# Attention blocks 0 and 1 ahead of block 15, a second pair of banks for the products, and a block's sum and choice last in a step

## The chip, the cores and the metric

One core of a Trainium2 chip. The metric is the device time of one execution in microseconds, as the median of several runs. Five engines work side by side, each through its own list of instructions in order: TensorE (PE, with its weight loads as PEld), VectorE (DVE), ScalarE (ACT), GpSimd (POOL) and SyncE (SP), which issues most DMAs. They meet at semaphores. PSUM has eight banks of 512 fp32 values per partition; TensorE's results land there.

## The reference, cut to what matters

```python
x = L0_attn_in_features                                  # (1, 4096, 256), fp32
x = x + attention(layernorm(x))                          # one head, causal, d_k = 256
x = x + experts(layernorm(x))                            # 8 experts, each token goes to its best 2
# attention: softmax(Q K^T / 16, causal) V Wo^T
# experts: softmax(x Wg) -> top 2, weights normalised; relu(x W1 + b1) W2 + b2 for each, weighted and added
```

## The kernel before

The 4096 tokens are 32 tiles of 128, or 16 pairs. A block is one pair of query tiles (256 queries); by causality block b attends to pairs 0 to b. A unit is one block against one pair of keys, so block b has b + 1 units and there are 136 in all. For precision every matrix is split into a high and a low part, and each product is three matmuls (line 536).

Blocks run in the order 0, 1, 2, 15, 14, ..., 3 (`ORDER`, line 42); `k` counts places in that order and `BIG` is the place of block 15. The pairs of x are prepared while blocks 0 to 2 and the scores of block 15 run, in the order `SEQ`: 0, 1, 2, 15, 3, ..., 14.

The work is laid out in steps, and all five engines walk the same loop `for s in range(END)`, each with its own part (PE from line 714, ACT 933, DVE 1266, POOL 1529, SP 464). Lists of steps written by hand say what falls in which step (lines 77 to 105). Each engine does the items of a step in the order of its loop's body, and a later item waits for an earlier one on the same engine.

- Scores: unit u has its scores in `SC_STEP[u]` (`scores`, L582, matmuls at L537). ACT saves them to a slot of a ring of 21 slots (L854), DVE keeps a running maximum (L1053) and three steps ahead of the product subtracts the maximum (`shift`, L1079), ACT takes the exponential two steps ahead (L864) and the high part one step ahead (L870), DVE the low part (`p_low`, L1008 through the helper `low`).
- Products: unit u multiplies its probabilities by the values in `PV_STEP[u]` (`weigh_values`, L640 to L644), into banks 3 and 4 (`ps_o`). A block's first product waits until the sum of the block ahead has been read out (line 630):

```python
if i == 0:
    pe.wait_ge(logit_ready, k)
```

- A block's end: one step after its last product DVE forms the sum (`attention_out`, L1089 to L1098: the product divided by the row sum, plus the residual from DRAM), then the statistics for the second layernorm (`x1_statistics`, L1105), both ahead of everything else in that step, and one step later the choice of two experts (`choose`, L1121 to L1134). POOL makes the scale (`x1_scale`, L1473 to L1478) and masks (`masks`, L1485), ACT normalises the rows (`x2_normalise`, L877), PE counts places (`rank`, L652, bank 7), DVE computes slots (`slots`, L1143), and POOL writes the rows into the experts' regions in DRAM (`prepare_rows` from L1497, `scatter`, L1514, four DMAs). SP stores the sum and loads the residual of the block two places later, in the step `R_STEP` of the rank.
- Preparing a pair of x: DVE takes statistics (`x_statistics`, L1015 to L1019), POOL the scale (`x_scale`, L1440 to L1446), ACT normalises three steps later (L831), PE transposes (L554, bank 5), ACT and DVE split it (`xt_hi`, `xt_lo`), PE computes values (`values`, banks 6 and 7) and queries (`queries`, bank 5), ACT (L843, L844) and DVE (`v_lo`) split the values. A bank that several users share is passed on with `take` (line 545): the next user waits until the one before has been read out.

Steps 0 to 25 hold the preparation, the first three blocks' units and the first scores of block 15; its first product falls in step 26, and from there each step has one unit's product and mostly one unit's scores. The last step is 155. Weights of the experts are loaded and split in between (`w1_low`, `w2_low`). After place 12 (`TAB`) a first table says which expert rows are complete; SP then loads eight tiles of them in step 148, ahead of that step's other items. After the steps come 71 expert turns (`turn`, PE line 771: up, transposes, down), in which the last two blocks' choice, rank and scatter have their own turns (lines 153 to 155).

## Time and profile before

| what | value |
|---|---|
| median of three runs (784.42 to 788.86) | 785.13 us |
| the profiled execution | 790.41 us |
| its span, first to last instruction | 788.4 us |
| mean granted TensorE clock | 0.981 of full speed |
| busy: PE, DVE, ACT, POOL | 733.1, 563.0, 416.5, 298.9 us |

A row of a group or of a timeline says: engine, line of the kernel, operation, what it writes and what it reads, how many, then times; in brackets the idle time ahead of it on its engine and what ended that. Neighbouring instructions of one timeline overlap a little, so the distance of two starts is what an instruction costs in a row of them. In the busy slices each digit is tenths of a slice of 19.7 us. The granted clock is 1.00 at 2.4 GHz and 0.50 at 1.2 GHz; a value between is a mean over both. The chain of waits goes back from the last instruction to what released it, step by step; it runs through TensorE for 71% of the span.

### The profile page before, as it was taken

Reading aid. Unit: us, or ns where it says so; the run is one execution under the profiler, and the core shown is the slowest. Engines: PE = TensorE matmul, PEld = TensorE weight load, DVE = VectorE, ACT = ScalarE, POOL = GpSimd, SP = SyncE. Lnnn points to the kernel's source line nnn. Section 1 sums busy time; section 2 is a strip of 40 time slices with the busy share of each in tenths; the row PEclk is TensorE's granted clock in tenths of the full one; section 3 lists DMA queues with packets and bytes.
Section 4 is the critical chain, followed back from the end, with each engine's and each line's share of the span. In section 5 each row is a group of like instructions: output and inputs, shape, how many; then the busy total and the mean of one; then the engine's idle time right before and its main releaser. Section 6 shows DMA issues by size and latency. Waiting matters only on the chain.

```text
span 788.4 us, 18209 instructions
## 1 busy us (share of the span) xinstructions
PE 733.1 (93%) x5534; PEld 695.7 (88%) x5535; DVE 563.0 (71%) x1429; ACT 416.5 (53%) x837; POOL 298.9 (38%) x456
## 2 busy tenths in 40 slices
PE   6877689999999999999999998789999999999994
PEld 5867689999999999999999998679988889899894
DVE  3696546779787877787877878867757666666662
ACT  4465555666676666566766656634433333433332
POOL 6066520003223131322423443635656444344443
PEclk9999879999999999999999999999999999999998
DMA  9101100212322111111114121774545654545443
GB/s 293 55 20 63 55 28 28 81 56 79 118 80 73 41 41 42 41 54 56 42 57 172 55 95 41 218 238 62 92 73 100 125 81 76 80 69 79 73 70 41
DMA packets 49454, 63.98 MB, mean 81 GB/s; under 512 B 5088, under 2 KB 41696, under 8 KB 49120
## 3 DMA queue, kind: packets, MB, share of 16 engines
q1 hardware_dynamic: 33328, 39.36, 16.8%
q0 software_dynamic: 15232, 23.09, 15.6%
q8 instruction: 43, 0.70, 0.4%
q10 hardware_dynamic: 816, 0.53, 0.2%
q14 instruction: 35, 0.29, 0.1%
HBM read 34.63 MB, written 28.34 MB: 80 GB/s over the span
## 4 chain that ended last, share of the span: by engine, by line
PE 71%; DVE 11%; issue 5%; DMA 4%; POOL 4%; ACT 2%; SPq 1%; POOLq 1%; DVEq 0%; ACTq 0%
PE ps L537 44%; PE ps L640 7%; PE ps L644 7%; PE ps L642 7%; PE ps L762 3%; PE ps L607 2%; DMA out<-y_sb,xf 2%; DVE x L1094 2%; DVE pair_max L1053 1%; POOL xg_rows L1514 1%; DMA x<-in_L_attn_in_features 1%; DMA xg_rows<-start 1%; DVE ring L1079 1%; POOL out L1555 1%; DVE stat L1015 1%
## 5 line engine op out<-in xcount | busy, mean ns | idle before, releaser
L640 PE MATMUL ps<-v_hi,p_hi 128*128 128x266 f32 x528 | 156.9, 297 | 10.9 <-DVE ring_lo L1008 5.6
L1555 POOL DMA_INDIRECT out<-y_sb,xf x71 | 110.9, 1562 | 132.0 <-ACT y_sb L977 71.5
L537 PE MATMUL ps<-q_hi,xt_hi 128*128 128x256 f32 (+1 forms) x544 | 155.1, 285 | 0.0
L537 PE MATMUL ps<-q_lo,xt_hi 128*128 128x256 f32 (+1 forms) x544 | 154.7, 284 | 0.0
L537 PE MATMUL ps<-q_hi,xt_lo 128*128 128x256 f32 (+1 forms) x544 | 154.7, 284 | 0.0
L644 PE MATMUL ps<-v_hi,ring_lo 128*128 128x266 f32 x528 | 151.4, 287 | 0.0
L642 PE MATMUL ps<-v_lo,p_hi 128*128 128x264 f32 x528 | 150.8, 286 | 0.0
L1008 DVE TENSOR_TENSOR ring_lo<-ring,p_hi 128x512 fp32r<-128x512 f32 (+1 forms) x136 | 91.0, 669 | 41.9 <-ACT p_hi L870 41.6
L854 ACT COPY ring<-ps 128x512 f32<-128x512 f32 (+1 forms) x136 | 78.1, 574 | 77.4 <-PE ps L537 77.3
L640 PEld LDWEIGHTS ps<-v_hi,p_hi 128*128 128x128 f32 x528 | 100.2, 190 | 16.4 <-DVE ring_lo L1008 7.6
L537 PEld LDWEIGHTS ps<-q_lo,xt_hi 128*128 128x128 f32 x544 | 105.0, 193 | 0.0
L537 PEld LDWEIGHTS ps<-q_hi,xt_lo 128*128 128x128 f32 x544 | 104.9, 193 | 0.0
L537 PEld LDWEIGHTS ps<-q_hi,xt_hi 128*128 128x128 f32 x544 | 104.8, 193 | 0.0
L870 ACT CAST p_hi<-ring 128x512 fp32r<-128x512 f32 (+1 forms) x136 | 82.7, 608 | 35.8 <-PE ps L644 35.0
L642 PEld LDWEIGHTS ps<-v_lo,p_hi 128*128 128x128 f32 x528 | 101.0, 191 | 0.0
L968 ACT ACTIVATE ht_hi<-ps 128x512 fp32r<-128x512 f32 x71 | 42.5, 598 | 110.5 <-PE ps L762 110.4
L644 PEld LDWEIGHTS ps<-v_hi,ring_lo 128*128 128x128 f32 x528 | 100.3, 190 | 0.0
L1473 POOL TENSOR_SCALAR x_var<-mv 128x2 f32<-128x2 f32 x16 | 6.1, 383 | 227.6 <-DVE mv L1111 227.4
L537 PE MATMUL ps<-w_hi,ht_hi 128*128 x284 | 85.8, 302 | 0.1
L864 ACT ACTIVATE ring<-ring 128x512 f32<-128x512 f32 (+1 forms) x136 | 84.6, 622 | 1.6 <-DVE ring L1079 0.7
L1079 DVE TENSOR_TENSOR ring<-ring,max_all 128x512 f32<-128x512 f32 x120 | 82.1, 684 | 0.0
L1053 DVE TENSOR_TENSOR pair_max<-ring,pair_max 128x512 f32<-128x512 f32 x105 | 72.4, 689 | 12.4 <-ACT ring L854 11.1
(211 smaller groups left out, 1681.5 us busy)
## 6 DMA issues: line engine op xcount, KB each, us to landing
xf<-xg_rows SPq DMA_DIRECT2D x71, 130.0 KB, 2.5
w_lo<-in_L_ffn_W SPq DMA_DIRECT2D x16, 512.0 KB, 3.8
x<-in_L_attn_in_features SPq DMA_DIRECT2D x16, 256.0 KB, 2.7
out<-x SPq DMA_DIRECT2D x16, 256.0 KB, 2.2
ring<-in_L_attn_in_features SPq DMA_DIRECT2D x14, 256.0 KB, 6.9
w_hi_parts<-w_hi SPq DMA_DIRECT2D x4, 512.0 KB, 2.9
w_lo_parts<-w_lo SPq DMA_DIRECT2D x4, 512.0 KB, 3.9
b_sb<-in_L_ffn_b SPq DMA_DIRECT2D x1, 2048.0 KB, 8.4
```

Source lines behind the costliest of these rows:

```text
L537: ins = nc.tensor.matmul(dst, a, b, start=start and k == 0, stop=stop and k == n - 1, skip_group_check=not check)
L640: nc.tensor.matmul(ps_o[:, j], hi, v_hi[:, kt], start=i == 0 and n == 0, stop=False, skip_group_check=True)
L642: nc.tensor.matmul(ps_o[:, j, 0:VL], hi, v_lo[:, kt], start=False, stop=False, skip_group_check=True)
L644: ins = nc.tensor.matmul(ps_o[:, j], lo, v_hi[:, kt], start=False, stop=end, skip_group_check=True)
L854: copy(slot(u), ps_s[:, u % 2, 0:width(u)]).then_inc(scores_saved, 1)
L864: nc.scalar.activation(slot(u), slot(u), ACT.Exp, scale=SCALE).then_inc(exp_done, 1)
L870: copy(p_hi[:, u % 2, 0:width(u)], slot(u)).then_inc(p_hi_done, 1)
L968: nc.scalar.activation(ht_hi[:, u % 2].rearrange("p c n -> p (c n)"), f_h[:, u % 2], ACT.Relu).then_inc(ht_hi_done, 1)
L1008: return V.tensor_tensor(dst, src, high.bitcast(F32), ALU.subtract)
L1053: ins = V.tensor_tensor(pair_max[:], to3(slot(u), 2 * P), so_far, ALU.max)
L1079: ins = V.tensor_tensor(to3(slot(u), 2 * P), to3(slot(u), 2 * P), m, ALU.subtract)
L1555: G.indirect_dma_start(out=out, out_offset=bass.IndirectOffsetOnAxis(ap=xf[:, u, C_TOK:C_TOK + 1].bitcast(U32), axis=0), in_=y_sb[:, u], i ...
```

## The change

- Block 2 goes to the end of the order: 0, 1, 15, 14, ..., 2. `BIG` becomes 2, the pairs are prepared in the order 0, 1, 15, 2, ..., 14, and the last block has three units. Steps 3 and 4 have no scores; block 15 has its scores in steps 5 to 20 and its first product in step 25. There are 158 steps; the last scores fall in step 149. Statistics of x pairs start in step 2 and their transposes in step 6, one a step.
- From block 15 on, products of every other place go to banks 6 and 7, which are the values' until step 23; the first product of a block waits for the sum two places ahead. The ranks and the first table of places 2 to 13 move from bank 7 to bank 5, which the queries use.
- On DVE the sum, the statistics and the choice of a block come behind everything else of their step but the weights' low parts; the statistics come one step after the sum, and the choice in the same step as the statistics (blocks 0 and 1: sums in steps 6 and 9, statistics in 8 and 12, choices in 8 and 14). On PE the rank comes behind the products of its step (blocks 0 and 1: steps 11 and 16); slots, rows, scatter and the load of the residual come one step after it.
- The first table comes after place 11, the eight loads of expert rows in step 150, ahead of the residual of place 14. For the last units the ring takes slots 10 to 13 first.
- In the expert turns rank, normalising, slots and scatter of the last block come one turn later; PE waits ahead of them for the slots of place 13, and for the last logits ahead of the second transpose of turn 1; ACT writes out three rounds by hand instead of two.

The diff, cut to its core ("k" for "b" and indices of the new lists are left out in several places):

```diff
@@ -25,7 +25,7 @@
-TAB = 12
+TAB = 11
 NA = 40
...
@@ -39,10 +39,10 @@
-ORDER = (0, 1, 2) + tuple(range(NP2 - 1, 2, -1))
+ORDER = (0, 1) + tuple(range(NP2 - 1, 1, -1))
 BIG = ORDER.index(NP2 - 1)
-SEQ = (0, 1, 2, NP2 - 1) + tuple(range(3, NP2 - 1))
+SEQ = (0, 1, NP2 - 1) + tuple(range(2, NP2 - 1))
 AT = {p: j for j, p in enumerate(SEQ)}
...
@@ -67,14 +67,15 @@
+    scores = [u if PLACE[u] < BIG else u + 2 for u in range(NU)]
     products = []
     for u in range(NU):
         k = PLACE[u]
         if k <= BIG:
-            products.append(max(last(k) + LEAD, products[-1] + 1 if products else 0))
+            products.append(max(scores[last(k)] + LEAD, products[-1] + 1 if products else 0))
         else:
             products.append(products[-1] + 1)
-    scores = list(range(NU))
     for u in reversed(range(last(BIG) + 1, NU)):
...
@@ -90,19 +91,23 @@
-T_STEP = [None, None, 0, 3] + [p + 5 for p in range(3, NP2 - 1)]
-V_STEP = [None, 1, 3, 6, 9, 11, 12, 14, 15, 16, 18, 19, 20, 21, 22, 24]
+T_STEP = [None, None, 0] + [p + 4 for p in range(2, NP2 - 1)]
+V_STEP = [None, 1, 3, 8, 9, 10, 11, 13, 14, 15, 16, 18, 19, 20, 21, 23]
 X_STEP = [None] * 4 + [s - 5 for s in T_STEP[4:]]
-Q_STEP = [None, None, 2, 5, 21] + [SC_STEP[first(k - 1)] + 1 for k in range(BIG + 2, NP2)]
 MAX_STEP = [PV_STEP[first(k)] - 4 for k in range(NP2)]
 OUT_STEP = [PV_STEP[last(k)] + 1 for k in range(NP2 - 1)]
-STAT_STEP = OUT_STEP[:NP2 - 2]
-X2_STEP = [s + 1 for s in STAT_STEP]
-L_STEP = [s + 1 for s in STAT_STEP]
-R_STEP = [s + 3 for s in STAT_STEP]
+STAT_STEP = [8, 12] + [s + 1 for s in OUT_STEP[BIG:NP2 - 2]]
+L_STEP = [8, 14] + [s + 1 for s in OUT_STEP[BIG:NP2 - 2]]
+X2_STEP = [10, 15] + [s + 2 for s in OUT_STEP[BIG:NP2 - 2]]
+R_STEP = [11, 16] + [s + 3 for s in OUT_STEP[BIG:NP2 - 2]]
 COPY_STEP = R_STEP[TAB] + 3
+Q_STEP = [None, None, 2, 20] + [next(s for s in range(SC_STEP[first(k - 1)] + 1, STEPS) if s - 1 not in R_STEP)
+                                for k in range(BIG + 2, NP2)]
+assert all(Q_STEP[k] < SC_STEP[first(k)] - 1 for k in range(BIG + 2, NP2))
...
@@ -112,7 +117,9 @@
     for u in range(NU):
-        k = max(k for k in range(SLOTS) if free[k] <= SC_STEP[u] and (holder[k] is None or free[k] < SC_STEP[u]))
+        ready = [k for k in range(SLOTS) if free[k] <= SC_STEP[u] and (holder[k] is None or free[k] < SC_STEP[u])]
+        k = max(ready, key=lambda k: (NU - 17 <= u < NU - 5 and k in range(10, 14), k))
         slot.append(k)
...
@@ -146,13 +153,13 @@
 assert all(a < b for jobs in (W1_STEP, W2_STEP) for a, b in zip(jobs, jobs[1:]))
-assert W1_STEP[-1] + W1_WAIT < END and W2_STEP[-1] + W2_WAIT + 1 < END and R_STEP[-1] < END
+assert W1_STEP[-1] + W1_WAIT < END and W2_STEP[-1] + W2_WAIT + 1 < END and R_STEP[-1] + 1 < END
 ROW_STEP = max(COPY_STEP, SC_STEP[-1]) + 1
 ROWS_STEP = STEPS - 4
 CHOOSE_TURN, MASK_TURN, STATS_TURN, SCALE_TURN = (3, 12), (2, 11), (4, 9), (4, 10)
-RANK_TURN, NORM_TURN, SLOTS_TURN, SCATTER_TURN = (6, 15), (7, 15), (8, 16), (9, 17)
-TAB_TURN, TAB_PS_TURN, TAB_COPY_TURN = 17, 22, 23
+RANK_TURN, NORM_TURN, SLOTS_TURN, SCATTER_TURN = (6, 16), (7, 16), (8, 17), (9, 18)
+TAB_TURN, TAB_PS_TURN, TAB_COPY_TURN = 18, 22, 23
 OPEN = 3
...
@@ -288,12 +295,18 @@
         ps = es.enter_context(nc.psum_tensor("ps", [P, 8, 512], F32))
-        ps_s, ps_m, ps_o = ps[:, 0:2, :], ps[:, 2, :], ps[:, 3:5, 0:VW]
+        ps_s, ps_m = ps[:, 0:2, :], ps[:, 2, :]
+        ps_o = [ps[:, 6:8, 0:VW] if k > BIG and (k - BIG) % 2 else ps[:, 3:5, 0:VW] for k in range(NP2)]
         ps_x, ps_v, ps_r = ps[:, 5, :], ps[:, 6:8, 0:WW], ps[:, 7, :]
-        ps_rank = ps_r[:, 4 * P - 2 * E:4 * P]
-        ps_count = ps_r[:, 4 * P - 4 * E:4 * P - 3 * E]
-        ps_tab, ps_word = ps_r[:, 0:3 * P].rearrange("p (k t) -> p k t", t=P), ps_r[:, 3 * P:3 * P + FR + 1]
+        ps_table = [ps[:, 5, :], ps_r]
+        in_x = [BIG <= k < NP2 - 2 for k in range(NP2)]
+        rank_bank = [ps[:, 5, :] if x else ps_r for x in in_x]
+        ps_rank = [r[:, 4 * P - 2 * E:4 * P] for r in rank_bank]
+        ps_count = [r[:, 4 * P - 4 * E:4 * P - 3 * E] for r in (rank_bank[TAB], rank_bank[NP2 - 1])]
+        ps_tab = [r[:, 0:3 * P].rearrange("p (k t) -> p k t", t=P) for r in ps_table]
+        ps_word = [r[:, 3 * P:3 * P + FR + 1] for r in ps_table]
         f_x, f_h, f_y = ps[:, 2, 0:D], ps[:, 5:7, :], ps[:, 3:5, 0:D]
...
@@ -487,7 +500,7 @@
                         load_rows(u, u)
-                for k in at_step(R_STEP, s):
+                for k in at_step(R_STEP, s - 1):
                     if k + 2 < NP2:
...
@@ -627,7 +640,11 @@
                 if i == 0:
-                    pe.wait_ge(logit_ready, k)
+                    pe.wait_ge(logit_ready, k if k <= BIG else k - 1)
+                    if k == BIG + 1:
+                        pe.wait_ge(v_done, NP2)
+                        pe.wait_ge(slots_ready, BIG)
                 pe.wait_ge(p_done, u + 1)
...
@@ -637,36 +654,36 @@
                         end = i == b and n == len(parts) - 1
-                        nc.tensor.matmul(ps_o[:, j], hi, v_hi[:, kt], start=i == 0 and n == 0, stop=False,
+                        nc.tensor.matmul(ps_o[k][:, j], hi, v_hi[:, kt], start=i == 0 and n == 0, stop=False,
...
-            def rank(b):
-                pe.wait_ge(hot_ready, b + 1)
-                take(r_bank, (slots_ready, b + 1))
+            def rank(k):
+                pe.wait_ge(hot_ready, k + 1)
+                take(x_bank if in_x[k] else r_bank, (slots_ready, k + 1))
...
@@ -716,10 +733,6 @@
                     queries(p)
-                for b in at_step(R_STEP, s):
-                    if b == TAB:
-                        count_rows(b)
-                    rank(b)
                 if s == COPY_STEP:
...
@@ -733,6 +746,10 @@
                     weigh_values(PV_AT[s])
+                for k in at_step(R_STEP, s):
+                    if k == TAB:
+                        count_rows(0, k)
+                    rank(k)
                 if s == ROWS_STEP:
...
@@ -756,6 +773,9 @@
                 pe.wait_ge(h_done, t + 1)
+                if isinstance(t, int) and t == 1:
+                    pe.wait_ge(logit_ready, NP2)
                 if not (isinstance(t, int) and t < 2):
...
@@ -763,6 +783,9 @@
+            pe.wait_ge(slots_ready, NP2 - 2)
+            if x_bank[0] is not None:
+                pe.wait_ge(*x_bank[0])
             pe.wait_ge(scores_saved, NU)
...
@@ -989,9 +1012,10 @@
                 turn(u, u)
-            for u in range(FU):
-                turn(FU + u, u)
-            with act.Fori(2, FR) as r:
+            for r in range(1, OPEN):
+                for u in range(FU):
+                    turn(r * FU + u, u)
+            with act.Fori(OPEN, FR) as r:
                 for u in range(FU):
...
@@ -1264,22 +1288,16 @@
             for s in range(END):
-                for b in at_step(OUT_STEP, s):
-                    attention_out(b)
-                for b in at_step(STAT_STEP, s):
-                    x1_statistics(b)
-                for p in at_step(V_STEP, s):
-                    v_low(p)
-                for p in at_step(Q_STEP, s):
-                    q_low(p)
-                for b in at_step(L_STEP, s):
-                    choose(b)
-                for b in at_step(R_STEP, s):
-                    slots(b)
-                    if b == TAB:
+                for k in at_step(R_STEP, s - 1):
+                    slots(k)
+                    if k == TAB:
                         first_table()
                 if s == COPY_STEP:
                     copy_tables(0)
+                for j in at_step(V_STEP, s):
+                    v_low(j)
+                for k in at_step(Q_STEP, s):
+                    q_low(k)
                 for k in at_step(MAX_STEP, s):
...
@@ -1294,6 +1312,12 @@
                     x_statistics(j)
+                for k in at_step(OUT_STEP, s):
+                    attention_out(k)
+                for k in at_step(STAT_STEP, s):
+                    x1_statistics(k)
+                for k in at_step(L_STEP, s):
+                    choose(k)
                 for n in at_step(W1_STEP, s - W1_WAIT):
...
@@ -1537,7 +1561,7 @@
                     x_scale(j)
-                for b in at_step(R_STEP, s):
+                for b in at_step(R_STEP, s - 1):
                     prepare_rows(b)
```

## Rows read from the trace of the kernel before

**Rows 1.** The page: busy time of TensorE, and the granted clock in 40 slices.

```profile
PE 733.1 (93%) x5534; PEld 695.7 (88%) x5535; DVE 563.0 (71%) x1429; ACT 416.5 (53%) x837; POOL 298.9 (38%) x456
...
PEclk9999879999999999999999999999999999999998
```

**Rows 2.** Windows: busy PE, PEld, DVE, ACT, POOL (instructions), granted clock, DMA share, GB/s.

```profile
137.20:470.00 332.80, 330.22 (x2718) 326.75 (x2717) 266.41 (x587) 214.92 (x394) 89.89 (x141) 1.00 0.21 69
470.00:519.90 49.90, 41.82 (x329) 39.32 (x328) 41.19 (x120) 30.44 (x58) 27.11 (x42) 1.00 0.49 150
...
21.30:137.20 115.90, 93.65 (x698) 90.07 (x697) 72.82 (x209) 61.90 (x147) 42.90 (x108) 0.91 0.13 42
```

**Rows 3.** Finer windows, the same columns.

```profile
93.00:96.00 3.00, 0.00 (x0) 0.00 (x0) 0.00 (x0) 1.43 (x5) 2.47 (x8) 0.97 0.13 44
...
105.00:108.00 3.00, 3.00 (x16) 3.00 (x16) 0.69 (x1) 1.08 (x3) 1.90 (x6) 0.50 0.04 17
...
140.00:160.00 20.00, 20.00 (x168) 20.00 (x167) 14.85 (x23) 12.95 (x22) 0.00 (x0) 1.00 0.22 80
```

**Rows 4.** Waits of TensorE from 20 to 140 us: total, times, longest.

```profile
PE ps L537 <- DVE v_lo L1008: 7.0, 3, 6.1
```

**Rows 5.** Timeline of VectorE from 34 to 70 us: start, duration, instruction.

```profile
34.27 0.42 DVE L1061 TENSOR_TENSOR block_max<-pair_max 128x256 f32<-128x256 f32 x1
...
37.35 0.74 DVE L1015 BATCH_NORM_STATS2 stat<-ring 128x6 f32<-128x256 f32 x2
...
38.41 0.56 DVE L1008 TENSOR_TENSOR ring_lo<-ring,p_hi 128x384 fp32r<-128x384 f32 x1
...
44.66 0.88 DVE L1094 SCALAR_TENSOR_TENSOR x<-ps,inv_sum,x 128x256 f32<-128x256 f32 x2
...
46.73 0.68 DVE L1008 TENSOR_TENSOR v_lo<-ps,v_hi 128x528 fp32r<-128x528 f32 x1
...
67.47 0.24 DVE L1121 MAX8 top<-logit 128x8 f32<-128x8 f32 x2 [2.78 <-POOL rows L1505]
...
69.01 0.68 DVE L1008 TENSOR_TENSOR ring_lo<-ring,p_hi 128x512 fp32r<-128x512 f32 x1
69.61 0.73 DVE L1053 TENSOR_TENSOR pair_max<-ring,pair_max 128x512 f32<-128x512 f32 x1
```

**Rows 6.** Timeline of POOL from 85 to 93 us.

```profile
85.53 0.20 POOL L1497 TENSOR_TENSOR rows<-ex,den 128x2 f32<-128x2 f32 x1
...
92.93 0.24 POOL L1473 TENSOR_SCALAR x_var<-mv 128x2 f32<-128x2 f32 x1
```

**Rows 7.** Timeline of ScalarE at 94 us.

```profile
94.57 1.09 ACT L877 ACTIVATE rows<-x,x_bias,x_rstd 128x256 f32<-128x256 f32 x2 [5.42 <-POOL x_bias L1478]
```

**Rows 8.** Timeline of VectorE from 116 to 120 us.

```profile
116.34 0.71 DVE L1008 TENSOR_TENSOR v_lo<-ps,v_hi 128x528 fp32r<-128x528 f32 x1 [1.18 <-ACT v_hi L844]
...
119.92 0.71 DVE L1008 TENSOR_TENSOR v_lo<-ps,v_hi 128x528 fp32r<-128x528 f32 x1 [1.18 <-ACT v_hi L844]
```

**Rows 9.** Timeline of TensorE: the first product of block 15.

```profile
137.20 0.29 PE L640 MATMUL ps<-v_hi,p_hi 128*128 128x266 f32 x1
```

**Rows 10.** Waits of TensorE from 470 to 523 us: total, times, longest.

```profile
PE ps L640 <- DVE logit L1098: 4.1, 3, 1.6
PE ps L640 <- DVE ring_lo L1008: 3.6, 7, 1.3
```

**Rows 11.** Timeline of SP's queue from 504 to 514 us.

```profile
504.13 8.36 SPq L454 DMA_DIRECT2D xf<-xg_rows  x8
...
513.06 0.40 SPq L408 DMA_DIRECT2D x<-in_L_attn_in_features  x1
```

**Rows 12.** Timeline of VectorE: the last block's sum.

```profile
521.08 0.88 DVE L1094 SCALAR_TENSOR_TENSOR x<-ps,inv_sum,x 128x256 f32<-128x256 f32 x2 [1.01 <-DMA x<-in_L_attn_in_features]
```

**Rows 13.** The page's DMA issues: count, KB each, median us to landing.

```profile
x<-in_L_attn_in_features SPq DMA_DIRECT2D x16, 256.0 KB, 2.7
```

**Rows 14.** Waits of TensorE from 555 to 600 us.

```profile
PE ps L660 <- POOL cums L1490: 1.8, 1, 1.8
```

More of the change, by code:

```diff
@@ new lines, in rank, with count_rows @@
+                nc.tensor.matmul(ps_rank[k], ones_h[:], flat(base_row), start=False, stop=False)
+                nc.tensor.matmul(ps_rank[k], ones_h[:], flat(cums), start=False, stop=True).then_inc(rank_ps, 1)
+            def count_rows(n, k):
+                pe.wait_ge(hot_ready, k + 1)
+                take(x_bank if in_x[k] else r_bank, None)
+                nc.tensor.matmul(ps_count[n], ones_h[:], base_row[:, 0], start=True, stop=False)
+                nc.tensor.matmul(ps_count[n], ones_h[:], cums[:, 1], start=False, stop=False)
+                nc.tensor.matmul(ps_count[n], ones_h[:], mask[:, 1], start=False, stop=True).then_inc(counts_ps, 1)
@@ L664, in spread_tables @@
             def spread_tables(n):
                 pe.wait_ge(tab_c_ready, n + 1)
-                take(r_bank, (tab_ready, n + 1))
+                take(r_bank if n else x_bank, (tab_ready, n + 1))
                 for k in range(3):
-                    nc.tensor.transpose(ps_tab[:, k], tab_c[:, k:k + 1].to_broadcast([P, P]), ident[:])
-                nc.tensor.matmul(ps_word, tab_cb[:].to_broadcast([P, P]), word_of[:], start=True, stop=True
+                    nc.tensor.transpose(ps_tab[n][:, k], tab_c[:, k:k + 1].to_broadcast([P, P]), ident[:])
@@ L670, in spread_tables @@
+                nc.tensor.matmul(ps_word[n], tab_cb[:].to_broadcast([P, P]), word_of[:], start=True, stop=True
                                  ).then_inc(tab_ps, 1)
@@ L1088, in attention_out @@
                 dve.wait_ge(pv_done, last(k) + 1)
-                V.reciprocal(inv_sum[:], ps_o[:, :, VL:VL + 1]).then_inc(inv_done, 1)
+                V.reciprocal(inv_sum[:], ps_o[k][:, :, VL:VL + 1]).then_inc(inv_done, 1)
                 dve.wait_ge(inv_done, k + 1)
```

32 lines of the change are left out of this document (12 added, 20 removed).

## The prediction

> **What bounds the kernel now.** I read the busy slices first. TensorE is busy for 93% of the span, at the full clock nearly everywhere, but not in the fifth and sixth of forty slices [rows 1]. So I cut the time ahead of the expert turns into three stages: the start up to the first product of block 15, the steps in which scores and products alternate, and the last blocks [rows 2]. In the second stage TensorE is busy for 330.2 of 332.8 us: only less work can shorten it. In the start it is busy for 93.65 of 115.9 us at a mean granted clock of 0.91. So 22 us are idle and about 10 us (0.09 of 115.9) of speed are lost: a good quarter of that stage. From 470 to 519.9 it idles for 8.1 us.
>
> Fine windows of the start show how the loss arises: TensorE does nothing from 93 to 96 us, and nine microseconds later it is busy all the time at 0.50, which is 1.2 instead of 2.4 GHz [rows 3]. The list of waits says that it then waited 6.1 us for the low half of one pair of values [rows 4]. Three orders of work lead there. VectorE writes a block's sum and statistics ahead of that step's low values: from 44.66 to 46.73 us nothing else runs on it; later it stands 2.78 us ahead of a choice, waiting for POOL's rows [rows 5]. POOL spends 7.4 us on preparing and scattering one block's rows, and the next block's statistics queue behind that [rows 6]. ScalarE waits 5.42 us for those statistics, with normalising, values and scores queued behind [rows 7]. So the start is bound by three queues in the wrong order, not by an engine.
>
> **The change, part by part.**
>
> *The start.* Block 2 leaves it, and the sum, statistics and choice of blocks 0 and 1 go to the end of steps, spread over steps 6 to 16. I walk VectorE's new list with present spacings: 0.60 us from a low probability to the maximum behind it, and the same for a shift, a low xt or a low value; 1.06 us for the statistics of a pair of x; 2.1 us for a block's sum with its statistics (with the reciprocal about 1.35 and 1.05); 1.5 us for a choice [rows 5]. Up to the maximum of block 1, at 34.7 us, nothing moves. Steps 2 to 5 then hold four pairs' statistics (4.2 us) and seven other pieces, some of them narrower (3.5 us, an estimate): 42.4. Steps 6 to 11 hold 18 regular pieces (10.7), six statistics (6.4), two sums (2.7), one block's statistics and choice (2.5), and about 0.7 us of hand-offs: 65.4. Slots of block 0 take 0.6, and TensorE starts the values of step 13 at 66.0.
>
> From there TensorE is the bound: a step with values, scores and a transpose takes 3.58 us, as low values now follow each other at 116.34 and 119.92 [rows 8]. Other steps go by matmuls, 168 in 20 us or 0.119 us each [rows 3]. Steps 13 to 16 take 14.3 us, step 17 (no values) 1.9, step 18 3.6, 19 3.0, 20 (with queries) 4.5, 21 and 22 3.2 each, 23 3.0, and 24 and 25 up to the first product 2.9: 105.6.
>
> Two additions. The rank of block 1, now last in step 16, needs masks from POOL, which come behind block 0's scatter. From VectorE's statistics of block 1 at 69.3: 1.6 us for the scale, as between POOL's 92.93 and ScalarE's 94.57 [rows 6, 7], 1.7 for a pair of x, 7.4 for rows and scatter, 1.7, and 1 for masks, so 82.7 against 80.3: 2.4 us, and another 1 us of hand-offs: 109. Gaps of some 2 us remain around steps 4, 7 and 16; the present start lost 10 us of speed to larger ones, and I take a fifth: 2 us. The first product of block 15 stands at 137.20 now [rows 9]; I put it at 111: **26 us gained**. Bounds: 33 (the bare sum, with 1.4 us of hand-offs fewer) and 10.1, the gain if nothing goes but block 2's own matmuls (below). I stay near the upper bound because each stall above has its cause removed by name.
>
> *Block 2 at the end.* Everything that it issues comes back behind the others: three score units, three product units, queries and transposes, 85 matmuls or 10.1 us, on a TensorE that has no idle time in the second stage. On VectorE it brings nine pieces of 0.6, and its maxima, queries, sum, statistics, choice and slots, together 11.6. VectorE is the tighter one there: after 470 TensorE waits 3.6 us for low probabilities and 4.1 for logits [rows 10]. I take **11 us lost**, between 10.1 and 11.6.
>
> *Alternating banks.* A block's first product no longer waits for the sum of the block ahead, only for the one before that. All three such waits lie after 470 [rows 10]; in the second stage there is none to win. Where they go, the low probability is late next, because VectorE has the same work to do either way. I take nothing; bounds are a gain of 4.1 and nothing. The Trainium skill (Perfetto Trace Analysis, section Optimizing Tensor Performance, Matmuls) asks that independent groups rotate through banks, so that draining one overlaps the next. By that rule the 4.1 us would be won and the sum would be 767 us.
>
> *The order at the end of a step.* Between 137 and 470 this is free: TensorE idles there for 2.6 us in all [rows 2], and a later sum delays only its own store and rows. The rank behind the products costs nothing: VectorE, whose slots wait for it, has then to wait for ScalarE's high probabilities in any case, and they for the same products. If that cover goes, the slots' 0.6 us delay one low probability for each block.
>
> *SP's queue.* Residual loads move one step back, and the eight loads of expert rows stand ahead of the last two instead of the last one. These eight occupy SP for 8.36 us, and the residual behind them left at 513.06 [rows 11]; the last sum started at 521.08, having waited 1.01 us for it [rows 12]. Now block 3's residual leaves about 8 us before the last product ends and is wanted some 2 us later, and block 2's can leave only after the store of block 3's sum, with 2.3 us of work left to cover it. At 2.7 us (the median of such loads [rows 13]) to 8 us of flight each stalls for 0 to 6 us, and the last low probability and all expert turns stand behind. I take 4.5 in place of 1.0: **3.5 lost**; bounds a gain of 1.0 and a loss of 10.
>
> *Expert turns.* The rank of the last block moves from turn 15 to 16, one turn of 3.5 us. It now waits 1.8 us for POOL's masks [rows 14]. I take 1.8 and a little for the clock dip behind: **2.5 gained**; bounds 3.5 and nothing. The waits added ahead of the turns (slots of block 4, the last logits) are met: VectorE does both before it adds the first bias.
>
> **Sum.** -26 + 11 + 3.5 - 2.5 = -14. The profiled execution took 790.41 us, 5.3 more than the median of three, 785.13; taking the difference off the median gives **771 us** (776.4 on the profiled one). About 0.5%, 4 us, is what can be told from no change here.
>
> **Rivals.**
> - *The start's waits move.* POOL's scatter still lasts 7.4 us, and the x pairs of blocks 14 and 15 and block 1's masks pass it. If it holds the transposes too, half of the gain goes: 784 at worst, 778 at its middle. Against it: normalising comes three steps after the statistics, about 10 us. Chance 0.14.
> - *The last residuals fly long.* Two flights of 8 us, each with a cover of about 2: 7.5 more than I take, 778. For it: the last one did take 8 us. Chance 0.12.
> - *The start is better than the walk* (bare sum, 33 us) and the logit waits are won: 760. Chance 0.08.
> - *Slower: the clock stays low in the start.* Gaps remain, and what follows a gap can run at 1.2 GHz, as now from 96 to 109 us. With TensorE the bound from step 13 on, every two microseconds at 1.2 GHz cost one. The change turns a loss once the first product comes later than 125.2, that is with 28 us at the lower level in addition to the 4 of my sum; at 36 us, most of the time from step 13 on, the result is 789. Against it: the present start, with far larger gaps, has some 21 us of it. The Trainium skill (TensorE: Matmul & The Clock Gate, section HAM oscillation) says that idle gaps between bursts throttle the array again, so that each burst starts cold; today's start agrees, with 0.50 after the empty window. Chance 0.06.
>
> **How the numbers follow.** The forecast keeps 0.60 and spans 764 to 778. Rivals one and two reach up to 784, and I take the range to 780; down to 761 it takes in most of the better case. Left out are the slow case, half of the better one and the worst of rivals one and two, together under 0.2. Faster by over 0.5% (below 781): 0.60 + 0.08 and most of the first two rivals, 0.85. Within: 0.09. Slower: 0.06.
>
> **What would show it.** Right: the first product of block 15 near 111; no wait of ScalarE for block statistics in the start; no wait for logits; the span from that product to the first expert turn 382.5 + 14.5 = 397 us; a wait of VectorE's last two sums for residuals of 1 to 4 us each; no wait of the last rank. The prediction is wrong if the first product comes after 120, if the clock in the start falls below 0.9, or if the last residuals cost over 8 us or nothing.

## The result and the profile after

The changed kernel takes **782.37 us** (median of 8 runs, 780.72 to 783.31) against 785.82 (8 runs, 784.42 to 789.43): a ratio of 0.9947, 95% interval 0.9926 to 0.9969. It is faster by 0.5%, not by the 1.8% of the forecast, and outside the range of 761 to 780.

I cut every execution below at the same two instants: the first product of block 15, and the first matmul of the expert turns. This gives a **start**, a **stretch** of attention, and the **expert turns**. First the page of the changed kernel (TensorE's busy time and slices, and the granted clock), as in [rows 1]:

```profile
PE 729.0 (94%) x5534; PEld 692.8 (89%) x5535; DVE 563.2 (72%) x1429; ACT 416.6 (53%) x837; POOL 293.0 (38%) x456
...
PE   6889899999999999999999998679999999999994
...
PEclk9989999999999999999999999889999999999998
```

The low clock of the fifth and sixth slices [rows 1] is gone (a short dip is left in the third). A new one has come in the 26th and 27th, the end of attention, where TensorE is also busy for 0.6 and 0.7 of the time. The windows, with the columns of [rows 2], cut at the two instants:

```profile
21.30:111.64 90.34, 79.06 (x612) 75.73 (x611) 62.06 (x173) 55.28 (x132) 36.06 (x92) 0.96 0.13 41
111.64:510.27 398.63, 382.98 (x3132) 377.84 (x3130) 317.73 (x742) 251.87 (x466) 114.73 (x194) 0.99 0.24 79
510.27:530.00 19.73, 14.84 (x80) 12.25 (x79) 10.17 (x35) 4.24 (x9) 5.82 (x7) 0.91 0.49 146
530.00:779.60 249.60, 237.75 (x1638) 214.37 (x1636) 164.90 (x456) 95.63 (x211) 122.96 (x102) 0.99 0.49 80
```

The first product stands at 111.64, not at 137.20 [rows 9]. The stretch behind it grew from 382.50 to 398.63, and in the first 20 us of the expert turns TensorE does 80 matmuls. The kernel before, cut in the same way (this execution and a second one, spoken of below), does 106 there:

```profile
137.20:519.70 382.50, 371.84 (x3043) 365.86 (x3042) 307.59 (x706) 245.36 (x451) 117.00 (x182) 1.00 0.25 80
...
519.70:539.40 19.70, 16.95 (x106) 14.33 (x105) 13.66 (x46) 5.91 (x13) 4.97 (x7) 1.00 0.53 152
```

```profile
133.52:516.01 382.49, 371.79 (x3043) 365.90 (x3042) 307.51 (x706) 245.51 (x451) 117.01 (x182) 1.00 0.25 80
```

Of the 16.1 us by which the stretch grew, 11.1 are busy time of TensorE, with 89 matmuls more, and 5.0 are idle time. What it stood idle for is in two lists of waits of the changed kernel, TensorE's from 110 to 550 us and ScalarE's from 111 to 511 (of ScalarE's the one group that grew much):

```profile
PE ps L657 <- DVE ring_lo L1032: 14.8, 17, 2.8
PE ps L550 <- DMA w_lo<-w_lo_parts: 2.9, 1, 2.9
...
```

```profile
ACT rows L900 <- POOL x_bias L1502: 25.5, 12, 5.0
```

The waits for logits of [rows 10] are gone. The waits for low weights (ring_lo) went from 5.1 us in nine to 14.8 in seventeen. ScalarE's wait for POOL's scale and bias, 1.9 us in two ahead of the change, is 25.5 us in twelve. One place shows both; here are VectorE, ScalarE, POOL and TensorE near 500 us:

```profile
495.76 0.74 DVE L1129 BATCH_NORM_STATS2 stat<-x 128x6 f32<-128x256 f32 x2
496.63 0.25 DVE L1135 BATCH_NORM_AGGREGATE mv<-stat 128x2 f32<-128x6 f32 x2
496.86 0.24 DVE L1145 MAX8 top<-logit 128x8 f32<-128x8 f32 x2
...
498.06 1.22 DVE L1032 TENSOR_TENSOR w_lo<-w_lo,w_hi 128x1024 fp32r<-128x1024 f32 x1
499.20 0.68 DVE L1032 TENSOR_TENSOR ring_lo<-ring,p_hi 128x512 fp32r<-128x512 f32 x1
499.80 0.68 DVE L1103 TENSOR_TENSOR ring<-ring,max_all 128x512 f32<-128x512 f32 x1
503.27 0.56 DVE L1032 TENSOR_TENSOR ring_lo<-ring,p_hi 128x384 fp32r<-128x384 f32 x1 [2.79 <-ACT p_hi L893]
```

```profile
501.38 1.09 ACT L900 ACTIVATE rows<-x,x_bias,x_rstd 128x256 f32<-128x256 f32 x2 [4.98 <-POOL x_bias L1502]
...
502.75 0.49 ACT L893 CAST p_hi<-ring 128x384 fp32r<-128x384 f32 x1
```

```profile
497.75 0.97 POOL L1538 DMA_INDIRECT xg_rows<-rows,slot_i  x1 [0.30 <-issue]
498.79 0.58 POOL L1497 TENSOR_SCALAR x_var<-mv 128x2 f32<-128x2 f32 x1
```

```profile
499.94 0.39 PE L657 MATMUL ps<-v_hi,p_hi 128*128 128x266 f32 x1 [2.83 <-DVE ring_lo L1032]
...
503.98 0.56 PE L657 MATMUL ps<-v_hi,p_hi 128*128 128x266 f32 x1 [1.01 <-DVE ring_lo L1032]
...
521.49 0.38 PE L550 MATMUL ps<-w_hi,ht_hi 128*128 x1 [2.92 <-DMA w_lo<-w_lo_parts]
```

VectorE does statistics, choice and an expert weight in one row, 3.4 us (495.76 to 499.20), and only then the low weight that TensorE waits for. ScalarE stands 4.98 us ahead of its normalised copy, since POOL begins the scale only behind a scatter, at 498.79, and the next high weight (502.75) stands behind that copy. The products from 503.98 run at half clock (granted 0.50 from 504 to 508 us, which is 1.2 GHz): 0.22 us from one start to the next up to 508.09, where 0.12 is usual. A last piece: the expert weights come back late (521.49).

### The profile page after: what moved, and what is told of

It is laid out like the page before. It is cut to its first block, busy times and chain, and to the rows that moved or that the text cites. A ratio compares the mean times of both kernels' runs of the same rounds, so it can differ in the third digit from the quotient of the medians.

```text
span 779.6 us, 18190 instructions
## 1 busy us (share of the span) xinstructions
PE 729.0 (94%) x5534; PEld 692.8 (89%) x5535; DVE 563.2 (72%) x1429; ACT 416.6 (53%) x837; POOL 293.0 (38%) x456
## 4 chain that ended last, share of the span: by engine, by line
PE 63%; DVE 13%; POOL 7%; issue 7%; DMA 5%; ACT 3%; POOLq 1%; DVEq 0%; SPq 0%; ACTq 0%
PE ps L550 40%; PE ps L657 6%; PE ps L661 5%; PE ps L659 5%; PE ps L782 3%; DVE pair_max L1077 2%; POOL xg_rows L1538 2%; PE ps L620 2%; DVE ring_lo L1032 2%; DVE ring L1103 1%; DMA out<-y_sb,xf 1%; DMA xf<-xg_rows 1%; DVE x L1118 1%; DVE stat L1129 1%; POOL x_rstd L1500 1%
## 5 line engine op out<-in xcount | busy, mean ns | idle before, releaser
L1497 POOL TENSOR_SCALAR x_var<-mv 128x2 f32<-128x2 f32 x16 | 4.2, 260 | 247.5 <-DVE mv L1135 247.3
L1538 POOL DMA_INDIRECT xg_rows<-rows,slot_i x64 | 70.5, 1102 | 27.6 <-issue 14.3
```

The lines of the kernel that those rows point to most:

```text
L1538: G.indirect_dma_start(out=xg, out_offset=bass.IndirectOffsetOnAxis(ap=slot_i[:, j, c:c + 1].bitcast(U32), axis=0), in_=rows[:, j, :], in_ ...
```

## The experiments

The table holds the three spans of every profiled execution, and for timed kernels the median and the ratio to the kernel before in the same call. The median of the kernel before differs by up to 1.3 us between the calls, so medians of two calls are compared no finer than that.

| kernel | first product | stretch | expert turns | median | ratio (95%) |
|---|---|---|---|---|---|
| before, three executions | 137.20, 133.52, 137.46 | 382.50, 382.49, 382.46 | 268.7, 266.5, 266.5 | 785.8 to 787.1 | 1 |
| changed | 111.64 | 398.63 | 269.3 | 782.37 | 0.9947 (0.9926 to 0.9969) |
| e1 copy later | 113.19 | 396.55 | 270.1 | 781.08 | 0.9914 (0.9883 to 0.9944) |
| e2 fetch first | 114.11 | 398.60 | 268.9 | 781.60 | 0.9928 (0.9900 to 0.9956) |
| e3 one ahead | 112.47 | 442.07 | 264.9 | 822.01 | 1.0454 (1.0417 to 1.0490) |
| e5 order first | 113.35 | 398.77 | 269.3 | 783.62 | 0.9971 (0.9954 to 0.9989) |
| e6 start alone | 113.97 | 403.49 | 269.3 | 786.88 | 1.0003 (0.9985 to 1.0021) |
| e7 start's order undone | 117.56 | 398.21 | 271.4 | 789.48 | 1.0047 (1.0030 to 1.0064) |
| e8 sum first | 110.52 | 397.51 | 267.1 | 777.68 | 0.9892 (0.9875 to 0.9910) |
| e9 sum first, copy later | 111.01 | 396.20 | 268.1 | 777.32 | 0.9901 (0.9876 to 0.9926) |
| e10 block 2 early | 130.12 | 385.61 | 267.7 | 785.41 | 0.9994 (0.9968 to 1.0020) |
| e12 tail spread | 112.18 | 394.17 | 265.3 | 774.78 | 0.9873 (0.9847 to 0.9898) |
| e13 early, mended | 130.22 | 379.27 | 267.7 | 780.49 | 0.9928 (0.9902 to 0.9953) |
| e14 mended, one ahead | 114.04 | 398.93 | 266.6 | 780.66 | 0.9939 (0.9914 to 0.9963) |
| e15 tail alone | 111.22 | 397.41 | 269.8 | 779.66 | 0.9924 (0.9897 to 0.9950) |
| e16 residual first | 113.90 | 391.93 | 267.0 | 774.56 | 0.9861 (0.9832 to 0.9891) |

**The kernel before, twice more (e4, e11).** Unchanged, profiled at 784.47 and 788.44 us.

> The kernel before, unchanged, profiled once more. Its first profiled execution was 790.41 us, 4.6 above the median of its runs. My theory: a part of the 25.6 us by which the first product of the last block came earlier in the changed kernel belongs to that one execution; here the first product comes at 132 to 135 us in place of 137.2 with the stretch from there to the first expert turn again 382 to 383 us. The rival: the slower part of that execution lay behind the start; then the first product comes at 136.5 to 137.5 us and the stretch behind it takes some 378 us.

> The kernel before, profiled a third time: how much its start and its expert turns vary by themselves (137.2 and 133.5 us to the first product of block 15, 268.7 and 266.5 us from the first expert turn to the end). I expect a first product at 132 to 137 us and the same 382.5 us behind it.

The first product came at 133.52, inside the 132 to 135, and at 137.46, just above the 132 to 137. The stretch repeats to 0.04 us; the start moves by 4 us and the expert turns by 2. So a start needs several looks (the twelve kernels with the new start and block 2 last average 112.6, from 110.5 to 114.1; the three of before 136.1), and a stretch needs fewer. Those three stretches have no half clock in them. For the changed kernel, which has, e7 below gives a second look, as its code is the same from block 15 on: 398.21 against 398.63.

**ScalarE's copy a step later (e1).**

```
-X2_STEP = [10, 15] + [s + 2 for s in OUT_STEP[BIG:NP2 - 2]]
+X2_STEP = [10, 15] + [s + 3 for s in OUT_STEP[BIG:NP2 - 2]]
```

> The changed kernel, with ScalarE's normalised copy of a block (x2_normalise) asked for three steps after the block's sum in place of two, for the blocks behind the first two. My theory: with the statistics at a step's end, ScalarE reaches that copy before POOL's scale and bias of the block are done, stands there up to 5.0 us with the next high part of the weights behind it, VectorE waits for that part, and TensorE for the ring. Then ScalarE's waits for POOL's x_bias fall from 25.5 us (12 times) to under 8, TensorE's waits for ring_lo from 14.8 us to some 6, and the time by 4 to 8 us against the changed kernel (774 to 778). The rival: VectorE's own end-of-step lump (statistics and choice ahead of the next low part) is what the ring waits for; then ScalarE's waits fall all the same, but the ring's stay at 12 or more and the time within 1.5 us.

ScalarE's waits for POOL fell from 25.5 us to 1.3, as both theories said. TensorE's waits for low weights fell only to 12.1 and the stretch by 2.1: the rival was nearer. The most striking row was mostly not the one on the path.

**The expert weights fetched ahead of the scatter (e2).** POOL issues both places' fetches straight behind its last step, and the third last block's rows after them.

> The changed kernel, with POOL's four transfers of the parked expert weights issued straight behind its last step, ahead of the scale and the scatter of the third last block. My theory: TensorE's new wait of 2.92 us for the low weights at the head of the first expert turns (521.5 us) is there because these four issues stand behind that scatter (507.2 to 512.6); moved ahead of it the wait goes, and the time falls by 2 to 4 us. The rival: the transfers can't start earlier than the products that read the parked room allow, or the expert turns wait for the last blocks' rows instead; then another wait takes its place at 521 to 525 us and the time stays within 1 us.

The rival again: the wait for the weights went, and another stood in its place. VectorE's last sum waited for its residual, and TensorE for the first bias behind that sum:

```profile
516.08 0.88 DVE L1118 SCALAR_TENSOR_TENSOR x<-ps,inv_sum,x 128x256 f32<-128x256 f32 x2 [3.00 <-DMA x<-in_L_attn_in_features]
```

```profile
518.24 1.12 PE L782 MATMUL ps<-ident,h_sb 128*128 128x128 f32 x4 [3.98 <-DVE h_sb L1334]
```

**The early release undone (e3).**

```
-                    pe.wait_ge(logit_ready, k if k <= BIG else k - 1)
+                    pe.wait_ge(logit_ready, k)
```

> The changed kernel, with TensorE waiting for the logits to be copied out one product ahead, as in the kernel before, while the products still alternate between the two places. My theory: the copy ran ahead of TensorE nearly everywhere, so the early release is worth little: some 3 to 6 us of waits for the logits come back in the trace, the waits for ring_lo fall by about as much, and the time moves by less than 1.5 us. The rival: the alternate banks earned their whole 4.1 us of the kernel before's waits; then it is slower by 3 to 5 us.

Both theories fell; it cost 40 us. The waits of TensorE in that kernel from 110 to 550 us:

```profile
PE ps L657 <- DVE logit L1122: 40.1, 13, 4.2
PE ps L657 <- DVE ring_lo L1032: 3.9, 4, 2.1
```

Thirteen blocks, thirteen waits of 3.1 us in the mean. The stretch is longer by 43.4 us:

```profile
112.47:554.54 442.07, 398.06 (x3131) 393.44 (x3130) 320.35 (x742) 252.64 (x466) 115.91 (x198) 0.95 0.22 72
```

Against the changed kernel's window, 28.4 us of that are idle time, since waits for low weights went as those for logits came, and 15.1 are busy time at a lower granted clock. With the sum last in VectorE's step, it comes behind the next low weight, the shift and the maximum, and TensorE stands until then. So the order and the alternating banks are one change, not two: the order is affordable only with the release a block later.

**The order undone, then the release as well (e5, e6).** In e5 behind the start:

```
             for s in range(END):
+                for k in at_step(OUT_STEP, s):
+                    if k >= BIG:
+                        attention_out(k)
+                for k in at_step(STAT_STEP, s):
+                    if k >= BIG:
+                        x1_statistics(k)
...
```

The choice goes ahead of the maximum in the same way; STAT_STEP and X2_STEP are one step earlier for these blocks; L_STEP stays. e6 is e5 with the line of e3; "the run before" in its expectation is e5.

> The changed kernel with one part undone: behind the start, VectorE takes a block's sum and statistics at the head of the step behind its last product, and the choice at the head of the next (ScalarE's copy and POOL's scale one step earlier with them), as in the kernel before; the alternating banks, the early release and the new start stay. My theory: the order at a step's end costs the stretch from the first product of block 15 to the first expert turn some 5 to 9 us (TensorE's waits for ring_lo, 14.8 us). Then that stretch falls from 398.6 to 390 to 394 us and the time to 774 to 778. The rival: TensorE waits in the last 40 us because VectorE then has block 2's work as well, in whatever order; then the stretch stays at 397 or more and the time within 1.5 us of the changed kernel.

> The run before, and TensorE waits for the logits one product ahead again: what is left of the change is its start (blocks 0 and 1 alone) and the order of the steps of block 2. My theory: with the sum at the head of a step this wait costs what it did in the kernel before, 4 us (4.1 in three waits), and a little for one block more: the stretch is 3 to 6 us longer than in the run before, against 43 with the sum last in a step. The rival: the banks earn nothing where the sum is early, since VectorE's low weights are late anyway; then the two runs agree within 1.5 us.

e5's stretch is the changed kernel's, 398.77 against 398.63: the rival. e6 is e5 plus 4.72 us in the stretch (3.3 in the medians). And e6, which has all of the new start, is no faster than the kernel before, 1.0003: what the start gained, the stretch gave back. The windows of e6 and of e5, and then TensorE's waits in e6 and in e5:

```profile
113.97:517.46 403.49, 386.89 (x3132) 380.65 (x3131) 319.28 (x742) 252.15 (x466) 115.79 (x195) 0.98 0.24 78
```

```profile
113.35:512.12 398.77, 381.08 (x3132) 377.05 (x3131) 318.68 (x742) 252.62 (x466) 114.97 (x194) 1.00 0.24 79
```

```profile
PE ps L657 <- DVE ring_lo L1032: 7.8, 7, 3.8
PE ps L657 <- DVE logit L1122: 7.7, 4, 2.7
```

```profile
PE ps L657 <- DVE ring_lo L1032: 15.7, 13, 4.1
PE ps L634 <- DVE q_max L1089: 1.9, 1, 1.9
```

This prices block 2's move beside the order of VectorE's step and the release of the kernel before: 403.49 - 382.50 = 21.0 us. (The rank behind the products, the first table and the loads are still the changed kernel's.) The 89 matmuls more (3132 - 3043) at 371.84 / 3043 = 0.122 us make 10.9, an estimate. Busy time grew by 386.89 - 371.84 = 15.05, so some 4.2 more are matmuls that took longer, with the mean granted clock at 0.98 in place of 1.00. Idle time grew from 10.66 to 16.60, by 5.9.

The same rows say where the 4.72 us from e6 to e5 come from, and it is not idle time. The waits for logits go (7.7 us), those for low weights grow by as much (7.8 to 15.7), and TensorE's idle time even rises from 16.60 to 17.69. Its busy time falls by 5.8 us for as many matmuls, with the granted clock at 1.00 in place of 0.98.

**The start's order undone (e7).** Sums, statistics and choices of blocks 0 and 1 go to the head of VectorE's step, and STAT_STEP, L_STEP, X2_STEP and R_STEP begin with [6, 9], [7, 11], [7, 11], [9, 13].

> The changed kernel with the start's order undone: sums and statistics of blocks 0 and 1 at the head of steps 6 and 9, choices at the head of steps 7 and 11, ScalarE's copies at 7 and 11, ranks at 9 and 13; block 2 still comes last of all. My theory: of the start's 22 to 25 us, block 2's leaving gives some 12, and the order the rest: the first product of block 15 comes at 118 to 124 us in place of 111.6 to 114.1, and the time is 5 to 10 us more than the changed kernel's. The rival: without block 2 the order matters little, since TensorE has other work at hand; then the first product comes before 115 us and the time stays within 2 us.

The first product comes at 117.56, just under my 118 to 124, and the time is 7 us over the changed kernel's. So of the start's 23.4 us (136.1 - 112.6), some 18.5 are block 2's leaving and 4.9 the order, where my theory had 12 for the leaving; e7's start is one look.

**Only the sums first (e8), with the copy later (e9), with the last lump taken apart (e12, e15).** e8 takes attention_out alone to the head of the step, as in the diff of e5; e9 adds the line of e1; e12 adds

```
+L_STEP[NP2 - 3] += 1
+X2_STEP[NP2 - 3] += 1
+R_STEP[NP2 - 3] += 1
...
+W2_LOW_STEP = [s + W2_WAIT + 1 for s in W2_STEP[:-1]] + [STEPS - 2]
...
-                for n in at_step(W2_STEP, s - W2_WAIT - 1):
+                for n in at_step(W2_LOW_STEP, s):
```

and e15 is these lines on the changed kernel.

> The changed kernel with the sums alone at the head of a step behind the start; statistics and choices stay last in the step behind it. It tells which of the two the ring waits for. My theory: VectorE's lump ahead of a low weight is the statistics, the choice and a job of the expert weights together, not the sum; then the waits for ring_lo stay above 10 us and the time within 2 us of the changed kernel. The rival: it is the sum's lateness that moves POOL's scale, ScalarE's copy and so the next high weights; then this run goes as the one with all three ahead.

> The run with the sums first (777.68), with ScalarE's copy one step later as well (three steps behind the sum). My theory: the copy's waits for POOL (18.8 us, 12 times, there) hold up high weights only where VectorE has no other lump, so the waits for ring_lo fall from 11.7 us to 8 to 10 and the time by 1 to 3 us. The rival: the lump on VectorE is the whole of it; the time stays within 1 us.

> The run with the sums first and the copy later, and the lump of the last steps taken apart: the choice, copy and rank of the third last block one step later, and the low half of the last parked expert weight (1.22 us on VectorE) at step 156 in place of 152. My theory: TensorE's wait of 2.83 us for ring_lo at 496 us stands behind statistics, choice and that weight in one row on VectorE; spread out, the wait goes, the clock doesn't fall in the last 10 us (0.52 there) and the time drops by 3 to 6 us against the run with the copy later. The rival: the last eight products have no score beside them, so TensorE idles between them and the clock falls all the same; then within 1.5 us.

> The changed kernel, with the last steps' lump alone taken apart (choice, copy and rank of the third last block one step later, the low half of the last parked expert weight at step 156 in place of 152). My theory: it gains the 2.5 us here that it gained on the run with sum first, and a part of the clock in the last 10 us: 777 to 781, with the wait of 2.83 us at 500 us gone. The rival: with the sums last in a step ScalarE's copy, which waits for POOL, holds the last high weights by itself; then within 1 us of the changed kernel.

e8 kept its waits (11.7 us), as I expected, yet was 4.7 us faster in the medians, which neither theory had. The stretch gave 1.1 of it; the profiled expert turns, 2.2 shorter (TensorE still stands idle at the weights, for 2.09 us in place of 2.92), and a start at the early end may be the rest, one look each. e9 took 1.3 off the stretch, and the median stayed: the rival. e12 gained 2.5 us more in the medians, and 2.0 in the stretch. The wait of 2.84 us that e9 has at 495.38 went, as I said. But a longer one stands at 501.54, and VectorE's rows show why:

```profile
499.74 0.88 DVE L1122 SCALAR_TENSOR_TENSOR x<-ps,inv_sum,x 128x256 f32<-128x256 f32 x2 [2.39 <-DMA x<-in_L_attn_in_features]
500.54 0.35 DVE L1126 SCALAR_TENSOR_TENSOR logit<-ps,inv_sum,x_logit 128x8 f32<-128x8 f32 x2
500.80 0.68 DVE L1036 TENSOR_TENSOR ring_lo<-ring,p_hi 128x512 fp32r<-128x512 f32 x1
```

```profile
501.54 0.39 PE L661 MATMUL ps<-v_hi,p_hi 128*128 128x266 f32 x1 [3.62 <-DVE ring_lo L1036]
```

That is the residual wait that the prediction priced and the changed kernel didn't have. e15 gained 2.7 us in the medians, inside my 777 to 781, with the wait of 2.83 us gone and a stretch of 1.2 less; its interval overlaps the changed kernel's.

**The residuals ahead of the rows (e16).** SP's residual loads go from `at_step(R_STEP, s - 1)` behind the eight row loads to `at_step(R_STEP, s)` ahead of them, on e12.

> The fastest run so far (774.78), with SP's residual loads one step earlier and so ahead of the eight loads of expert rows for the second last block, as in the kernel before. There the second last sum waits 2.39 us for its residual at 499.7 us, the next low weight stands behind it, and TensorE waits 3.62 us. My theory: this is the wait that the forecast priced at 3.5 us; without it the time falls by 2 to 4 us, to 771 to 773, and no clock dip follows. The rival: the rows come later in turn, and the first expert turn waits for them; within 1 us.

The wait left that sum and the stretch fell by 2.2. The last sum then waited 2.45 us for its own residual, TensorE 3.43 us for the bias behind it, and the turns grew by 1.7: 774.56, the same as e12. My theory's gain was given back one block later.

**Block 2 early (e10), and mended (e13); the banks' price in the mended kernel (e14).** e10 sets ORDER, SEQ, TAB, the scores' steps, T_STEP and V_STEP as before, and begins STAT_STEP, L_STEP, X2_STEP, R_STEP with [7, 11, 15], [8, 13, 17], [9, 14, 18], [10, 15, 19]. e13 puts the edits of e12 on e10; e14 is e12 with the line of e3.

> The changed kernel with block 2 back ahead of block 15, at the kernel before's steps; sums, statistics and choices last in a step (for the three early blocks spread over steps 6 to 17), banks and early release as changed. My theory: moving block 2 only shifts its time (some 17 us off the start, 17 to 21 onto the end), and what the change earns comes from the banks (about 4.7 us) and the start's order (about 6): the first product of block 15 comes at 127 to 131 us, the stretch behind it takes 378 to 381 us, and the time is 774 to 779, under the changed kernel. The rival: the start's order earns its 6 us only because block 2 is gone; then the first product stays at 133 to 137 and the time is 781 to 784.

> The run with block 2 early (785.41), mended like the fastest run so far: sums first behind the start, ScalarE's copy three steps behind the sum, the last lump taken apart. Against that fastest run (774.78) it prices the move of block 2 alone. My theory: the move is nearly even, since 17 us leave the start and 11 to 13 come back; then this kernel takes 776 to 781, with the stretch behind the first product at 378 to 381 us. The rival: the move itself costs and only the mending gains; then it is under 774.

> The fastest run so far (774.78), with TensorE waiting for the logits one product ahead again: the price of the alternating banks where the sum comes first in its step. By the runs with all three pieces first (4.7 us between them in that stretch, 3.3 in the medians) I expect 2 to 6 us more: 777 to 781. The rival: the low weight's waits take the place of the logits' waits; within 1 us.

e10's start is as I said (130.12), its stretch is not: 385.61, 3.1 us longer than before the change, with the banks, and the whole is a draw. Its start shows the order's worth again: 6 us, with block 2 in place. Mended, the stretch is 379.27, and there the move of block 2 is worth having: 774.78 against 780.49, 17.6 us (130.2 to 112.6) off the start for 14.9 on the stretch, and less in the turns. In the changed kernel the same move costs 398.63 - 385.61 = 13.0 us of the stretch. So it has three prices, 13.0, 14.9 and 21.0, by what stands beside it.

The banks are worth 5.9 us in the mended kernel (e14 against e12), 4.8 of them in the stretch. The windows of e14 and of e12 show 1.5 us less idle time and 3.2 less busy time, again at a higher granted clock:

```profile
114.04:512.97 398.93, 385.05 (x3132) 379.87 (x3131) 319.12 (x742) 252.25 (x466) 110.00 (x195) 0.99 0.24 81
```

```profile
112.18:506.35 394.17, 381.82 (x3131) 377.14 (x3130) 318.46 (x742) 252.40 (x466) 111.33 (x195) 1.00 0.25 82
```

## Why the prediction was wrong

By spans, before (mean of three) to the changed kernel, with the mean of 12 for the start: start -23.4, stretch +16.1, expert turns +2.1, in sum -5.2, within the interval of the measurement (-2.4 to -5.8 us). The forecast had -26, +14.5 and -2.5. So of the 8.8 us that are missing, 2.6 lie in the start, 1.6 in the stretch and 4.6 in the expert turns, which by themselves move by 2.

*The start* was right in mechanism and nearly in size. TensorE's waits for low values, 13 us in the start before, are 2.4. The rank's wait for POOL is 2.6 us, where the walk had 2.4; the clock is 0.96. Of the 2.6 us too many, about 1.1 come from measuring against 137.20, when three executions of the kernel before average 136.1; the rest is a first product at 112.6 in the mean, not 111. The slower rivals, waits that move within the start and a low clock, did not occur.

*Block 2 at the end* is the term that was mis-sized: 11 us within 10.1 to 11.6, and it measured 13.0 beside the changed order and banks (e10 to the changed kernel), 14.9 in the mended kernels (e13 to e12) and 21.0 beside the order and release of before (e6). I counted its matmuls nearly right (85 for 89, which make 10.9 us), and took VectorE's work for the upper bound. But I added that work to a stage whose end already idled 8 us: in e6 it came with 5.9 us more idle time and some 4.2 of slower matmuls.

*Alternating banks* were taken at nothing; they earn 4.7 us in the stretch (e6 to e5; 3.3 in the medians) and 5.9 us mended. The swap of waits that I gave as the reason did happen: in e5 the low weights cost 7.9 us more, for 7.7 us of logits. What I left out is the clock: as many matmuls take 5.8 us less busy time in e5 than in e6, and 3.2 less in e12 than in e14. The rule of the Trainium skill (Perfetto Trace Analysis, section Optimizing Tensor Performance, Matmuls) would have given 4.1, near what was measured. The trace agrees with it in that the waits for logits went; but in e5 TensorE's idle time did not shrink with them, so that the figure came near by another way.

*The order at the end of a step* was called free because "a later sum delays only its own store and rows". With the wait of before it delays the next block's first product by 3.1 us each time (e3), so its price hung on the banks that I had set at nothing. With the banks it was even in the stretch (e5), but sums first is better (e8), and with block 2 early the order and the banks together make the stretch 3.1 us longer (e10). Nor was the long middle part free: from the first product to 60 us ahead of the expert turns TensorE idles for 2.2 us before, 4.9 in e10 and 5.8 in the changed kernel.

*SP's residuals*: no wait in the changed kernel, where I had 4.5 us, 3.5 more than before. The work that covers the flights was longer than I reckoned: from issue to sum 11.9 us for the second last (494.11 to 506.03; I had about 10) and 3.35 for the last (507.42 to 510.77; I had 2.3). The mechanism exists all the same: e2, e12 and e16 met such waits, of 3.00, 2.39 and 2.45 us, while e1, e8, e9 and e15, all with a shorter stretch than the changed kernel's, met none.

*Expert turns*: the last rank's wait went, as said (no such wait from 555 to 600 us). The gain was lost ahead of it: behind POOL's scatter the parked weights were fetched late, TensorE waited 2.92 us, the clock fell, and 26 matmuls fewer were done in 20 us. With the fetch ahead of the scatter that wait goes (e2), and the residual's takes its place. I priced the waits ahead of the turns on VectorE, and not POOL's queue.

So the test named beforehand, "397 us" for the stretch, came out at 398.6 by luck: 11 + 3.5 was forecast. Taken apart by way of e6 and e5, 21.0 - 4.7 - 0.1 was measured; by way of e10, 3.1 + 13.0. A sum that fits does not confirm its terms. And all the rivals but one lay in the start, where the trace was best known; the loss lay at the far end, where the moved work was put.

What stays open: how the slower matmuls in e6 depend on the single idle gaps, and so why the release brings a higher clock; and e8's gain, of which 1.1 us is shown in the stretch and the rest by one execution. Half clock did follow gaps here (granted 0.50 from 501.6 to 508 us of the changed kernel, behind the wait of 2.83 us). The Trainium skill (TensorE: Matmul & The Clock Gate, section HAM oscillation) says that idle gaps between bursts throttle the array again, and these rows agree. But behind the 3.62 us gap of e12 the clock of the next 8 us was 0.79, better than the 0.50 to 0.67 of the 12 us behind e8's 2.83: a longer single gap was not the worse one.

## What to carry to other kernels

Work that is moved is priced where it lands: on a stage whose last steps already idle, the price was 13.0 to 21.0 us for matmuls of 10.9, by the order and the buffers beside it. Parts of a change that meet in one semaphore (a buffer more, and the place of the work that empties it) are weighed as a pair, each with and without the other; the order without the release cost 40 us here. And a wait that disappears at a pipeline's end is followed to the next transfer in the queue before its gain is counted: weights, second last residual and last residual took turns at 2.4 to 3 us each.

## What was not expected of the hardware

The stretch of the kernel before repeats to 0.04 us in three executions, while its start differs by 4 us: the spread between runs has a place. Matmuls at half clock count as busy: in the stretch the same 3132 matmuls take 386.89 us of busy time in e6 and 381.08 in e5. So a gain in the clock looks like less work, and can be missed in a list of waits.
